# Moving the rope, the normalisation and p_lo to other tiles in an attention kernel on eight cores

## The chip, the cores and the metric

One Trainium2 chip with eight cores; each core computes one of eight images and none waits for another. The metric is the device time of the slowest core in microseconds, the median of several executions. Each core has five engines, each working through its own queue in the order of the program: TensorE (PE) multiplies, VectorE (DVE), ScalarE (ACT) and GpSimd (POOL) work elementwise, SyncE (SP) issues DMAs. They meet only through semaphores.

## The reference, cut to what matters

```python
def _L0_conv_ref(x, rope, qkv_w, qkv_b, proj_w, proj_b):     # x: (8, 32, 32, 768)
    qkv = jnp.einsum('bnc,cd->bnd', x.reshape(B, N, C), qkv_w) + qkv_b
    q, k, v = qkv.reshape(B, N, 3, nh, hd).transpose(2, 0, 3, 1, 4)   # nh = 12, hd = 64
    q = _apply_rope_cat(q, rope)                             # t * cos + _rot_half(t) * sin
    k = _apply_rope_cat(k, rope)
    attn = jax.nn.softmax(jnp.einsum('bhqd,bhkd->bhqk', q * SCALE, k), axis=-1)
    out = jnp.einsum('bhqk,bhkd->bhqd', attn, v)
    return jnp.einsum('bhwc,cd->bhwd', out.transpose(0, 2, 1, 3).reshape(B, H, W, C), proj_w) + proj_b

x = x + _L0_conv_ref(_gn(x), ...)                            # _gn: group norm over 32 groups
```

## The kernel before, in words

An image has N = 1024 tokens and C = 768 channels. The twelve heads are taken as six pairs of two (2 x 64 rows fill the 128 partitions). Every fp32 operand of a matmul is split into a high part and a low part, so each product is made of three, or of two.

The main loop goes over the pairs `p`, and within a pair over 32 tiles `i`: two heads x two halves of the queries x eight key tiles of 128; eight tiles make a unit. For each tile TensorE makes the scores two tiles ahead (L1058, L1059), ScalarE takes the exponential twice (L611 into `p_hi`, L612 into `st`), VectorE takes the difference (`p_low`, L804, into `p_lo`), and TensorE multiplies both by v (`values`: L1071 with p_hi, L1077 with p_lo). GpSimd adds up p_hi for the denominators (`add_up`, L523, L528, L536), and splits that sum (`split_sum`, L541, after ScalarE's L677). At odd tiles with i % 8 = 1 `split_sum` comes first, and then the `add_up` of the next two tiles.

In the same loop the next pair `e = p + 1` is prepared between the tiles: TensorE projects q, k and v (L996), ScalarE evacuates them with the bias (L625), SyncE turns the halves of q and k by DMA (`rotate`, four DMAs a half, L350), GpSimd multiplies by cos and sin (`rope`, L508, L509), VectorE adds the two products (`rope_add`, L810), ScalarE rounds (`round_qk`, L636, into `q_hi` or `k_hi`), VectorE takes the low part (`qk_lo`, L814), and SyncE spreads them over the operand tiles (`spread`). v is transposed on TensorE; ScalarE takes its high part (L643), VectorE its low part (`v_lo`, L818). The weights are loaded (`load_w`, L338) and split (L591 on ScalarE, L793 on VectorE).

Where in a pair each of these steps stands is written out by hand in tables that map a tile to steps: `ROPE` for GpSimd, `ROPE_ADD`, `LOW` and `SPLIT_W` for VectorE, `ROUND` for ScalarE (L69 to L78). Each engine's loop looks them up tile by tile, so the tables are the order of its queue. SyncE's order is that of the lines L410 to L467.

The denominators are brought into columns (`sums_to_columns`), inverted on VectorE (`reciprocals`), and spread over the partitions (`spread_reciprocals`, its second DMA into `recip_b`). GpSimd multiplies `att` by them (`normalise`, L552), the previous pair's second head at tile 22 and the own first head at tile 31; it counts in `att_done`. In the last pair, which prepares nothing, ScalarE and VectorE split `att` of the finished pairs (L681, L856), GpSimd splits the projection's weights (L571), and the output projection starts (L1014).

Of the kernel before, what the change touches and what calls it, by code (L numbers as in the profile page):

```python
# [12 lines left out]
N, C, H = 1024, 768, 12  # L13
D = C // H
# [53 lines left out]

SPLIT_W = {5: "k", 13: "v", 28: "q"}  # L69
FIRST_SPLIT_W = {6: "v", 28: "q"}  # L70
ROPE = {7: [("q", 0)], 8: [("q", 1)], 14: [("k", 0), ("k", 1)]}
ROPE_ADD = {10: [("q", 0)], 11: [("q", 1)], 19: [("k", 0), ("k", 1)]}
ROUND = {14: "q", 20: "k"}
LOW = {16: "q", 20: "k"}


RECIPROCALS = {11: -1, 24: 1}
NORMALISE = {22: -1, 31: 1}  # L78


LAST_UNIT = PAIRS * UNITS - 1
# [93 lines left out]
def build(nc, xT, wqkv, bqkv, ropeT, wp, bp, out):  # L175
# [12 lines left out]
    with ExitStack() as ctx:  # L188
# [134 lines left out]
        def sum_chain(unit):  # L323


            half = unit % HALVES
            if unit >= (PAIRS * 2 - 1) * HALVES:
                return PAIRS * 2 - 1, slice(0, D), slice(0, Q)
            return unit // HALVES, slice(0, P), slice(0, N)
# [4 lines left out]
        def _(sp):  # L334
            def load_w(o, e):

                sp.wait_ge(wlo_done, W_AT[o, e])
                sp.dma_start(w_raw[:], w_v[e, "qkv".index(o)]).then_inc(w_load, 16)  # L338
# [39 lines left out]
            def spread_reciprocals(unit):  # L378
                n, rows, cut = sum_chain(unit)
                part = slice(unit // 2 % 2 * D, unit // 2 % 2 * D + D)  # L380
                sp.wait_ge(recip_done, n + 1)
                sp.dma_start(rd[cut].rearrange("(p j) -> p j", j=KT), cols_inv[rows, :]).then_inc(rd_store, 16)
                sp.wait_ge(rd_store, n * 16 + 16)
                if n >= 2:

                    sp.wait_ge(att_done, n - 1)
                sp.dma_start(recip_b[part, cut],
                             rd[cut].rearrange("(o n) -> o n", o=1).to_broadcast([D, cut.stop - cut.start])).then_inc(rb_load, 16)

# [20 lines left out]
            for p in range(PAIRS):  # L410
                e, nxt = p + 1, p < LAST
                if p:

                    sp.wait_ge(st_done, p * TILES)
                for o in "qk" if p else "k":
                    spread(p, 1, o)
                if nxt:
                    if p:
                        load_w("k", e)
                    load_w("v", e)  # L420
                else:
                    for t in range(len(wp_raw), CT):
                        sp.wait_ge(wplo_done, t - len(wp_raw) + 1)
                        sp.dma_start(wp_raw[t % len(wp_raw)], wp_v[t]).then_inc(wp_load[t % len(wp_raw)], 16)

                    sp.wait_ge(wplo_done, len(wp_raw))
                    for c in range(2):
                        sp.dma_start(res[c], res_v[c]).then_inc(res_load[c], 16)
                if p:
                    sums_to_columns(p * UNITS - 1)  # L430
                if nxt:
                    for half in range(HALVES):
                        rotate(e, "q", half)
                else:
                    for c in range(2, CT):
                        if c == 2:
                            sp.wait_ge(x_done, X_AT["tr", LAST, 1] + 1)
                        elif c == 3:
                            for h in range(2):
                                sp.wait_ge(set_load[h]["q"], PAIRS * SET["q"])  # L440
                                sp.wait_ge(kb_load[h], PAIRS * 16)
                        elif c == 5:
                            sp.wait_ge(wplo_done, CT)
                        sp.dma_start(res[c], res_v[c]).then_inc(res_load[c], 16)
                if p:
                    spread_reciprocals(p * UNITS - 1)
                if nxt and e + 1 < PAIRS:
                    load_w("q", e + 1)
                if nxt:
                    rotate(e, "k", 0)  # L450
                sums_to_columns(p * UNITS)
                if nxt:
                    rotate(e, "k", 1)

                    sp.wait_ge(st_done, p * TILES + TILES // 2)
                    spread(e, 0, "q")
                if nxt:
                    spread(e, 0, "k")
                sums_to_columns(p * UNITS + 1)
                if nxt:  # L460
                    if e == LAST:

                        sp.wait_ge(wlo_done, len(W_ORDER))
                        for t in range(len(wp_raw)):
                            sp.dma_start(wp_raw[t], wp_v[t]).then_inc(wp_load[t], 16)
                spread_reciprocals(p * UNITS + 1)
                sums_to_columns(p * UNITS + 2)  # L467
# [9 lines left out]
        def _(pool):  # L477
# [62 lines left out]
                pool.wait_ge(sumhi_done, unit + 1)  # L540
                g.tensor_tensor(sum_lo[:], acc_sum[:], sum_hi[:], ALU.subtract).then_inc(sumlo_done, 1)  # L541

            def normalise(unit):
                n, _, cut = sum_chain(unit)
                part = slice(unit // 2 % 2 * D, unit // 2 % 2 * D + D)

                pool.wait_ge(rb_load, n * 16 + 16)
                pool.wait_ge(u_free, unit + 1)
                for j in range(cut.stop // Q):
                    cols_j = slice(j * Q, j * Q + Q)  # L550
                    out_att = att[part, unit // UNITS, cols_j]
                    m = g.tensor_tensor(out_att, out_att, recip_b[part, cols_j], ALU.mult)  # L552
                m.then_inc(att_done, 1)
                if part.start:

                    pool.wait_ge(att_done, n + 1)


            pool.wait_ge(gn_dve, 5)
# [1 line left out]
            for p in range(PAIRS):  # L561
                e, nxt = p + 1, p < LAST
                for i in range(TILES):
                    if i % KT == 1 and p * UNITS + i // KT:
                        split_sum(p * UNITS + i // KT - 1)
                    if i % 2 and i + 1 < TILES and p * UNITS + (i + 1) // KT < LAST_UNIT:
                        add_up(p, i + 1)
                    if p == LAST:
                        for t in WP_SPLIT.get(i, ()):
                            pool.wait_ge(wphi_done, t + 1)  # L570
                            g.tensor_tensor(xn_lo[:, t * C:t * C + C], wp_raw[t % len(wp_raw)], xn_hi[:, t * C:t * C + C],  # L571
                                            ALU.subtract).then_inc(wplo_done, 1)
                    if nxt:
                        for job in ROPE.get(i, ()):
                            rope(e, *job)
                    if i in NORMALISE and p * UNITS + NORMALISE[i] > 0:
                        if NORMALISE[i] < 0:

                            pool.wait_ge(fold_done, p * UNITS + 3)
                        normalise(p * UNITS + NORMALISE[i])  # L580
            normalise(LAST_UNIT - 1)

            pool.wait_ge(atthi_done, 2 * LAST + 1)
            g.tensor_tensor(att_lo(LAST, 0), att[:, LAST, 0:Q], att_hi(LAST, 0), ALU.subtract).then_inc(lastlo_done, 1)
# [2 lines left out]
        def _(act):  # L587
# [137 lines left out]
            for p in range(PAIRS):  # L725
                e, nxt, made, turned_v = p + 1, p < LAST, evacuations(p), transposes(p)
                splits = SPLIT_W if p else FIRST_SPLIT_W
                for i in range(TILES):
# [25 lines left out]
                    if p == LAST:  # L754
                        if i == 0:

                            act.wait_ge(x_done, X_AT["v", LAST, 1] + 1)
                        for t in WP_SPLIT.get(i, ()):
                            act.wait_ge(wp_load[t % len(wp_raw)], 16 * (t // len(wp_raw)) + 16)
                            a.copy(xn_hi[:, t * C:t * C + C], wp_raw[t % len(wp_raw)]).then_inc(wphi_done, 1)  # L760
                        if i == ATT_LATE:

                            act.wait_ge(st_done, LAST * TILES + TILES // 2)
                        for t in ATT_SPLIT.get(i, ()):

                            act.wait_ge(att_done, 2 * t + 2)
                            split_att(t)
            act.wait_ge(pv_done, PAIRS * TILES)
            act.wait_ge(u_free, LAST_UNIT)
# [2 lines left out]
            act.wait_ge(fold_done, LAST_UNIT)  # L772
            for part, cut in quarters:
                a.copy(last_low[part, :], u2[D:P, cut]).then_inc(lastlow_done, 1)
            act.wait_ge(att_done, 2 * LAST + 2)
            split_att(LAST, [0])
            act.wait_ge(lastatt_done, 2)
            split_att(LAST, [1])
# [2 lines left out]
        def _(dve):  # L781
# [139 lines left out]
            for p in range(PAIRS):  # L921
                e, nxt, turned_v = p + 1, p < LAST, transposes(p)
                splits = SPLIT_W if p else FIRST_SPLIT_W
                for i in range(TILES):
                    if i % KT == 0 and p * UNITS + i // KT:
                        unit_sum(p * UNITS + i // KT - 1)
                    if i in turned_v:
                        v_lo(*turned_v[i])
                    for j in y_jobs_at(p, i):
                        if j[0] == "max":  # L930
                            maximum(j)
# [1 line left out]
                        reciprocals(LAST_UNIT - 1)  # L933
                    if i < TILES - 2 or nxt:
                        p_low(p + (i + 2) // TILES, (i + 2) % TILES)
                    if nxt and i in splits and (splits[i], e + (splits[i] == "q")) in W_AT:
                        split_next(splits[i], e + (splits[i] == "q"))
                    if nxt:
                        for job in ROPE_ADD.get(i, ()):
                            rope_add(e, *job)  # L940
                    if nxt and i in LOW:
                        qk_lo(e, LOW[i])
                    if i in RECIPROCALS and p * UNITS + RECIPROCALS[i] > 0:
# [304 lines left out]
```

## Time and profile before

| what | value |
|---|---|
| runs (us) | 531.15, 531.07, 530.38; median 531.07 |
| profiled execution, its time | 531.23 us |
| its span, slowest core (3) | 529.5 us (all cores: 525.3 to 529.5) |
| PE busy | 477.8 us (90%) |
| DVE, POOL, ACT busy | 420.1 (79%), 360.4 (68%), 348.7 us (66%) |
| mean DMA rate | 92 GB/s |

The span is counted from the first to the last instruction of a core; the execution's time is 1.7 us longer. The pairs take some 70 us each; in front of them stand the group norm and the first projections, behind them the rest of the output projection. In rows of the trace the numbers ahead of an instruction are its start and its length in us; "x2" joins two that follow each other; in brackets stand the idle time of the engine ahead of it and what ended that. In lists of waits stand the total, how many times, and the longest.

### The profile page before, as it was taken

How to read it: one execution, taken by the hardware profiler on the slowest of the kernel's cores; microseconds unless marked ns; L12 is line 12 of the kernel's file. 1: busy time of each engine (PE TensorE's matmuls, PEld its weight loads, DVE VectorE, ACT ScalarE, POOL GpSimd, SP SyncE). 2: the span in 40 equal slices, each digit the busy share in tenths (PEclk: the TensorE clock that was granted, in tenths of full speed). 3: DMA queues.
4: the chain of work that ended last, by engine and by line, in shares of the span. 5: the costliest groups of instructions: out<-in, count | busy, mean ns of one | idle time of the engine just before them, and what ended most of it. 6: DMA issues, size and time to landing. Idle time of an engine off the chain costs nothing.

```text
span 529.5 us, 7023 instructions; the slowest of 8 cores (525.3 to 529.5 us)
## 1 busy us (share of the span) xinstructions
PE 477.8 (90%) x2086; PEld 371.6 (70%) x2086; DVE 420.1 (79%) x625; ACT 348.7 (66%) x606; POOL 360.4 (68%) x271
## 2 busy tenths in 40 slices
PE   0399999989999999999899999999999728999997
PEld 0288578666887777887778877788777416877785
DVE  5666579988788988779888898878898798575665
ACT  0442368878778687877788697777877928454630
POOL 5100039997769998698998599986989964535620
PEclk9999999999999999999999999999999958999999
DMA  8626721330622335214324235062145632200006
GB/s 208 199 59 141 177 71 30 81 81 21 151 70 71 87 74 121 79 40 121 71 61 110 71 89 121 21 150 70 42 107 172 132 127 107 72 4 1 20 12 238
DMA packets 24229, 48.72 MB, mean 92 GB/s; under 512 B 9344, under 2 KB 9344, under 8 KB 24192
## 3 DMA queue, kind: packets, MB, share of 16 engines
q1 hardware_dynamic: 24192, 48.28, 35.3%
q8 instruction: 17, 0.28, 0.2%
q14 instruction: 20, 0.16, 0.1%
HBM read 19.80 MB, written 3.19 MB: 43 GB/s over the span
## 4 chain that ended last, share of the span: by engine, by line
PE 66%; DVE 12%; issue 9%; ACT 8%; DMA 3%; POOL 1%; SPq 1%; ACTq 0%; DVEq 0%; POOLq 0%
PE bx L996 16%; PE by L1101 7%; PE bx L1014 7%; PE u L1077 6%; PE st L1058 6%; PE st L1059 6%; PE u L1071 6%; PE st L996 4%; DVE maxes L825 3%; DMA att<-xT 2%; ACT st L612 2%; DVE p_lo L804 2%; DVE raw_k L810 2%; PE by L1107 2%; PE st L1014 2%
## 5 line engine op out<-in xcount | busy, mean ns | idle before, releaser
L611 ACT ACTIVATE p_hi<-st 128x512 fp32r<-128x512 f32 x192 | 114.9, 598 | 86.7 <-PE st L1059 84.5
L804 DVE TENSOR_TENSOR p_lo<-st,p_hi 128x512 fp32r<-128x512 f32 x192 | 130.7, 683 | 22.6 <-ACT st L612 21.8
L528 POOL TENSOR_TENSOR acc<-acc,p_hi 128x512 f32<-128x512 f32 x92 | 126.5, 1396 | 27.8 <-ACT p_hi L611 23.1
L825 DVE TENSOR_REDUCE maxes<-by 128x1 f32<-128x512 f32 x192 | 124.7, 683 | 25.3 <-PE by L1101 25.2
L612 ACT ACTIVATE st<-st 128x512 f32<-128x512 f32 x192 | 114.5, 596 | 0.0
L523 POOL TENSOR_TENSOR acc<-p_hi 128x512 f32<-128x512 f32 x46 | 62.9, 1386 | 49.3 <-ACT p_hi L611 49.3
L1077 PE MATMUL u<-p_lo,vs 128*128 128x512 f32 x192 | 77.9, 406 | 5.2 <-DVE p_lo L804 3.7
L1071 PE MATMUL u<-p_hi,vs 128*128 128x512 f32 x192 | 77.7, 405 | 1.5 <-issue 1.5
L1058 PE MATMUL st<-qa,ka 128*128 128x512 f32 x192 | 76.2, 397 | 2.6 <-ACT qb L649 2.6
L1101 PE MATMUL by<-ka,qa 128*128 128x512 f32 x184 | 65.2, 408 | 13.6 <-DVE maxes L825 13.1
L1059 PE MATMUL st<-qb,kb 128*128 128x512 f32 x192 | 75.7, 394 | 0.0
L996 PE MATMUL bx<-xn_hi,w_hi 128*128 128x512 f32 x174 | 68.5, 394 | 0.2 <-DVE w_lo L793 0.2
L996 PE MATMUL bx<-xn_lo,w_hi 128*128 128x512 f32 x174 | 68.3, 392 | 0.0
L996 PE MATMUL bx<-xn_hi,w_lo 128*128 128x512 f32 x174 | 68.2, 392 | 0.0
L1101 PEld LDWEIGHTS by<-ka,qa 128*128 128x128 f32 x184 | 35.0, 190 | 28.5 <-DVE maxes L825 20.8
L1077 PEld LDWEIGHTS u<-p_lo,vs 128*128 128x128 f32 x192 | 36.7, 191 | 18.4 <-DVE p_lo L804 7.6
L541 POOL TENSOR_TENSOR sum_lo<-acc_sum,sum_hi 128x512 fp32r<-128x512 f32 x23 | 31.1, 1351 | 22.1 <-ACT sum_hi L677 21.8
L1058 PEld LDWEIGHTS st<-qa,ka 128*128 128x128 f32 x192 | 36.4, 190 | 11.8 <-issue 4.7
L1071 PEld LDWEIGHTS u<-p_hi,vs 128*128 128x128 f32 x192 | 36.6, 191 | 9.6 <-issue 3.2
L1059 PEld LDWEIGHTS st<-qb,kb 128*128 128x128 f32 x192 | 36.4, 189 | 8.0
L996 PEld LDWEIGHTS bx<-xn_hi,w_hi 128*128 128x128 f32 x174 | 32.7, 188 | 8.6 <-ACT raw_k L625 0.7
L996 PEld LDWEIGHTS bx<-xn_hi,w_lo 128*128 128x128 f32 x174 | 32.7, 188 | 7.1
(211 smaller groups left out, 802.8 us busy)
## 6 DMA issues: line engine op xcount, KB each, us to landing
w_raw<-wqkv SPq DMA_DIRECT2D x16, 384.0 KB, 3.7
ka<-k_hi SPq DMA_DIRECT2D x24, 256.0 KB, 4.3
att<-xT SPq DMA_DIRECT2D x6, 512.0 KB, 9.4
rot<-raw_q SPq DMA_DIRECT2D x48, 64.0 KB, 2.0
qa<-q_hi SPq DMA_DIRECT2D x12, 256.0 KB, 3.0
qb<-q_hi SPq DMA_DIRECT2D x12, 256.0 KB, 3.7
qa<-raw_q SPq DMA_DIRECT2D x12, 256.0 KB, 4.3
kb<-raw_k SPq DMA_DIRECT2D x12, 256.0 KB, 4.4
```

The lines of the kernel that those rows point to most:

```text
L523: m = g.tensor_tensor(acc[:, j], p_hi[:, j], p_hi[:, 2 + j], ALU.add)
L528: m = g.tensor_tensor(acc[:, j], acc[:, j], p_hi[:, 2 * r + j], ALU.add)
L611: a.activation(p_hi[:, k], st[:, n % ST], ACT.Exp, scale=SCALE).then_inc(hi_done, 1)
L612: a.activation(st[:, n % ST], st[:, n % ST], ACT.Exp, scale=SCALE).then_inc(exp_done, 1)
L804: v.tensor_tensor(p_lo[:, n % (KT // 2)], st[:, n % ST], p_hi[:, i % KT], ALU.subtract).then_inc(lo_done, 1)
L825: v.tensor_reduce(maxes[:, i // 2, i % 2:i % 2 + 1], by[:, bank], AX.X, ALU.max, negate=True).then_inc(y_free[bank], 1)
L996: return t_.matmul(bank, wt[:, t * P:t * P + P], xt[:, t * N + half * Q:t * N + half * Q + Q], start=i == 0, stop=i == PROD - 1)
L1058: t_.matmul(st[:, n % ST], ka[h][:, key], qa[h][:, qs], start=True, stop=False)
L1059: t_.matmul(st[:, n % ST], kb[h][:, key], qb[h][:, qs], start=False, stop=True).then_inc(st_done, 1)
L1071: t_.matmul(u1[:], vs[h][:, k, 0:2 * D], p_hi[:, k], start=k == 0, stop=k == KT - 1)
L1077: t_.matmul(u2[:], vs[h][:, k, D:3 * D], p_lo[:, n % (KT // 2)], start=k == 0, stop=k == KT - 1).then_inc(pv_done, 1)
L1101: m = t_.matmul(by[:, bank], queries[:, qt * P:qt * P + P], keys[:, kh * Q:kh * Q + Q], start=True, stop=True)
```

## The change

- `ROPE`: q's halves from tiles 7 and 8 to 6 and 9; k's halves, both at tile 14 before, stand at 14 and 18. `ROPE_ADD`: q's from 10 and 11 to 8 and 11, k's, both at 19 before, stand at 17 and 19. `LOW` of k goes from tile 20 to 21.
- SyncE issues the rotation of q's first half ahead of the load of v's weights; the second half keeps its place behind the sums' columns.
- `normalise` multiplies both heads of the previous pair at tile 22, over 128 partitions, in two instructions; before there were two for each head. In the last pair the heads are still taken by themselves. `att_done` then counts pairs, and the waits on it follow.
- VectorE takes `p_low` of a tile ahead of `v_lo`, which stood before the maxima.

```diff
@@ -68,14 +68,14 @@
 
 SPLIT_W = {5: "k", 13: "v", 28: "q"}
 FIRST_SPLIT_W = {6: "v", 28: "q"}
-ROPE = {7: [("q", 0)], 8: [("q", 1)], 14: [("k", 0), ("k", 1)]}
-ROPE_ADD = {10: [("q", 0)], 11: [("q", 1)], 19: [("k", 0), ("k", 1)]}
+ROPE = {6: ("q", 0), 9: ("q", 1), 14: ("k", 0), 18: ("k", 1)}
+ROPE_ADD = {8: ("q", 0), 11: ("q", 1), 17: ("k", 0), 19: ("k", 1)}
 ROUND = {14: "q", 20: "k"}
-LOW = {16: "q", 20: "k"}
+LOW = {16: "q", 21: "k"}
 
 
 RECIPROCALS = {11: -1, 24: 1}
-NORMALISE = {22: -1, 31: 1}
+NORMALISE = 22
 
 
 LAST_UNIT = PAIRS * UNITS - 1
@@ -383,7 +383,7 @@
                 sp.wait_ge(rd_store, n * 16 + 16)
                 if n >= 2:
 
-                    sp.wait_ge(att_done, n - 1)
+                    sp.wait_ge(att_done, n // 2)
                 sp.dma_start(recip_b[part, cut],
                              rd[cut].rearrange("(o n) -> o n", o=1).to_broadcast([D, cut.stop - cut.start])).then_inc(rb_load, 16)
 
@@ -417,6 +417,7 @@
                 if nxt:
                     if p:
                         load_w("k", e)
+                    rotate(e, "q", 0)
                     load_w("v", e)
                 else:
                     for t in range(len(wp_raw), CT):
@@ -429,8 +430,7 @@
                 if p:
                     sums_to_columns(p * UNITS - 1)
                 if nxt:
-                    for half in range(HALVES):
-                        rotate(e, "q", half)
+                    rotate(e, "q", 1)
                 else:
                     for c in range(2, CT):
                         if c == 2:
@@ -540,20 +540,19 @@
                 pool.wait_ge(sumhi_done, unit + 1)
                 g.tensor_tensor(sum_lo[:], acc_sum[:], sum_hi[:], ALU.subtract).then_inc(sumlo_done, 1)
 
-            def normalise(unit):
-                n, _, cut = sum_chain(unit)
-                part = slice(unit // 2 % 2 * D, unit // 2 % 2 * D + D)
-
-                pool.wait_ge(rb_load, n * 16 + 16)
-                pool.wait_ge(u_free, unit + 1)
-                for j in range(cut.stop // Q):
-                    cols_j = slice(j * Q, j * Q + Q)
-                    out_att = att[part, unit // UNITS, cols_j]
-                    m = g.tensor_tensor(out_att, out_att, recip_b[part, cols_j], ALU.mult)
+            def normalise(pair, rows, cols):
+
+                for j in range(cols // Q):
+                    cut = slice(j * Q, j * Q + Q)
+                    out_att = att[rows, pair, cut]
+                    m = g.tensor_tensor(out_att, out_att, recip_b[rows, cut], ALU.mult)
                 m.then_inc(att_done, 1)
-                if part.start:
-
-                    pool.wait_ge(att_done, n + 1)
+
+            def normalise_pair(pair):
+
+                pool.wait_ge(rb_load, (2 * pair + 2) * 16)
+                pool.wait_ge(u_free, pair * UNITS + UNITS)
+                normalise(pair, slice(0, P), N)
 
 
             pool.wait_ge(gn_dve, 5)
@@ -571,14 +570,18 @@
                             g.tensor_tensor(xn_lo[:, t * C:t * C + C], wp_raw[t % len(wp_raw)], xn_hi[:, t * C:t * C + C],
                                             ALU.subtract).then_inc(wplo_done, 1)
                     if nxt:
-                        for job in ROPE.get(i, ()):
-                            rope(e, *job)
-                    if i in NORMALISE and p * UNITS + NORMALISE[i] > 0:
-                        if NORMALISE[i] < 0:
-
-                            pool.wait_ge(fold_done, p * UNITS + 3)
-                        normalise(p * UNITS + NORMALISE[i])
-            normalise(LAST_UNIT - 1)
+                        if i in ROPE:
+                            rope(e, *ROPE[i])
+                    if p and i == NORMALISE:
+                        normalise_pair(p - 1)
+
+            pool.wait_ge(rb_load, (2 * LAST + 1) * 16)
+            pool.wait_ge(u_free, LAST * UNITS + 2)
+            normalise(LAST, slice(0, D), N)
+            pool.wait_ge(att_done, LAST + 1)
+            pool.wait_ge(rb_load, (2 * LAST + 2) * 16)
+            pool.wait_ge(u_free, LAST * UNITS + 3)
+            normalise(LAST, slice(D, P), Q)
 
             pool.wait_ge(atthi_done, 2 * LAST + 1)
             g.tensor_tensor(att_lo(LAST, 0), att[:, LAST, 0:Q], att_hi(LAST, 0), ALU.subtract).then_inc(lastlo_done, 1)
@@ -763,7 +766,7 @@
                             act.wait_ge(st_done, LAST * TILES + TILES // 2)
                         for t in ATT_SPLIT.get(i, ()):
 
-                            act.wait_ge(att_done, 2 * t + 2)
+                            act.wait_ge(att_done, t + 1)
                             split_att(t)
             act.wait_ge(pv_done, PAIRS * TILES)
             act.wait_ge(u_free, LAST_UNIT)
@@ -772,7 +775,7 @@
             act.wait_ge(fold_done, LAST_UNIT)
             for part, cut in quarters:
                 a.copy(last_low[part, :], u2[D:P, cut]).then_inc(lastlow_done, 1)
-            act.wait_ge(att_done, 2 * LAST + 2)
+            act.wait_ge(att_done, LAST + 2)
             split_att(LAST, [0])
             act.wait_ge(lastatt_done, 2)
             split_att(LAST, [1])
@@ -924,8 +927,6 @@
                 for i in range(TILES):
                     if i % KT == 0 and p * UNITS + i // KT:
                         unit_sum(p * UNITS + i // KT - 1)
-                    if i in turned_v:
-                        v_lo(*turned_v[i])
                     for j in y_jobs_at(p, i):
                         if j[0] == "max":
                             maximum(j)
@@ -933,11 +934,12 @@
                         reciprocals(LAST_UNIT - 1)
                     if i < TILES - 2 or nxt:
                         p_low(p + (i + 2) // TILES, (i + 2) % TILES)
+                    if i in turned_v:
+                        v_lo(*turned_v[i])
                     if nxt and i in splits and (splits[i], e + (splits[i] == "q")) in W_AT:
                         split_next(splits[i], e + (splits[i] == "q"))
-                    if nxt:
-                        for job in ROPE_ADD.get(i, ()):
-                            rope_add(e, *job)
+                    if nxt and i in ROPE_ADD:
+                        rope_add(e, *ROPE_ADD[i])
                     if nxt and i in LOW:
                         qk_lo(e, LOW[i])
                     if i in RECIPROCALS and p * UNITS + RECIPROCALS[i] > 0:
```

## Rows read from the trace of the kernel before

**Rows 1.** TensorE's waits over the span: line, what for; total, times, longest
```profile
PE by L1101 <- DVE maxes L825: 13.1, 5, 10.9
...
PE u L1077 <- DVE p_lo L804: 3.7, 5, 1.5
```

**Rows 2.** The waits of ScalarE and of GpSimd over the span
```profile
ACT k_hi L636 <- DVE raw_k L810: 14.5, 6, 6.9
...
POOL raw_q L508 <- DMA rot<-raw_q: 20.1, 8, 4.5
```

**Rows 3.** GpSimd's timeline, pair 1: start, length, instruction
```profile
176.68 1.29 POOL L508 TENSOR_TENSOR raw_k<-raw_k,cos 128x512 f32<-128x512 f32 x1 [0.60 <-DMA rot<-raw_k]
...
179.18 1.29 POOL L541 TENSOR_TENSOR sum_lo<-acc_sum,sum_hi 128x512 fp32r<-128x512 f32 x1
```

**Rows 4.** GpSimd's timeline ahead of the last pair
```profile
407.13 2.53 POOL L523 TENSOR_TENSOR acc<-p_hi 128x512 f32<-128x512 f32 x2
```

**Rows 5.** GpSimd's timeline, pairs 2, 3 and 4
```profile
243.68 2.51 POOL L508 TENSOR_TENSOR raw_k<-raw_k,cos 128x512 f32<-128x512 f32 x1 [0.93 <-DMA rot<-raw_k]
...
248.62 1.30 POOL L508 TENSOR_TENSOR raw_k<-raw_k,cos 128x512 f32<-128x512 f32 x1 [1.18 <-DMA rot<-raw_k]
...
251.11 1.74 POOL L541 TENSOR_TENSOR sum_lo<-acc_sum,sum_hi 128x512 fp32r<-128x512 f32 x1
...
318.27 1.29 POOL L508 TENSOR_TENSOR raw_k<-raw_k,cos 128x512 f32<-128x512 f32 x1
...
388.44 1.29 POOL L508 TENSOR_TENSOR raw_k<-raw_k,cos 128x512 f32<-128x512 f32 x1 [1.32 <-DMA rot<-raw_k]
```

**Rows 6.** VectorE's timeline, pairs 2, 3 and 4
```profile
249.93 3.48 DVE L810 TENSOR_TENSOR raw_k<-raw_k,rot 128x512 f32<-128x512 f32 x2
...
254.52 2.38 DVE L814 TENSOR_TENSOR raw_k<-raw_k,k_hi 128x1024 fp32r<-128x1024 f32 x1 [0.52 <-ACT k_hi L636]
256.82 2.08 DVE L804 TENSOR_TENSOR p_lo<-st,p_hi 128x512 fp32r<-128x512 f32 x3
...
320.45 2.60 DVE L810 TENSOR_TENSOR raw_k<-raw_k,rot 128x512 f32<-128x512 f32 x2
...
390.82 2.41 DVE L810 TENSOR_TENSOR raw_k<-raw_k,rot 128x512 f32<-128x512 f32 x2
```

**Rows 7.** ScalarE's timeline, pair 2, tile 23
```profile
255.01 0.59 ACT L612 ACTIVATE st<-st 128x512 f32<-128x512 f32 x1
```

**Rows 8.** VectorE's timeline, pair 1
```profile
179.23 3.49 DVE L810 TENSOR_TENSOR raw_k<-raw_k,rot 128x512 f32<-128x512 f32 x2
```

**Rows 9.** GpSimd's timeline, pair 0
```profile
86.83 1.29 POOL L508 TENSOR_TENSOR raw_q<-raw_q,cos 128x512 f32<-128x512 f32 x1
...
104.44 2.28 POOL L509 TENSOR_TENSOR rot<-rot,sin 128x512 f32<-128x512 f32 x1
```

**Rows 10.** ScalarE's timeline, pair 0
```profile
88.59 0.61 ACT L677 CAST sum_hi<-acc_sum 128x512 fp32r<-128x512 f32 x1
```

**Rows 11.** VectorE's timeline, pair 0
```profile
109.88 2.84 DVE L810 TENSOR_TENSOR raw_k<-raw_k,rot 128x512 f32<-128x512 f32 x2
```

**Rows 12.** SyncE's timeline, pair 2: the DMA issues of k's rotation
```profile
239.45 1.75 SPq L350 DMA_DIRECT2D rot<-raw_k  x3
```

**Rows 13.** VectorE's timeline, pair 2: the split of v's weights
```profile
236.94 2.05 DVE L793 SCALAR_TENSOR_TENSOR w_lo<-w_raw,rstd,w_hi 128x768 fp32r<-128x768 f32 x1 [0.87 <-ACT w_hi L591]
```

**Rows 14.** Groups of instructions: busy us, mean ns, then idle us ahead
```profile
L552 POOL TENSOR_TENSOR att<-att,recip_b 64x512 f32<-64x512 f32 x23 | 30.1, 1327 | 8.6 <-DMA recip_b<-reciprocals 8.2
```

**Rows 15.** VectorE's timeline, tile 29 of pair 4 and the last pair
```profile
412.31 0.69 DVE L818 TENSOR_TENSOR vs<-bx,vs 128x512 fp32r<-128x512 f32 x1 [2.03 <-ACT vs L643]
...
422.05 10.56 DVE L856 TENSOR_TENSOR w_hi<-att,xn_hi 128x512 fp32r<-128x512 f32 x1
```

**Rows 16.** GpSimd's timeline, last pair
```profile
420.59 1.84 POOL L571 TENSOR_TENSOR xn_lo<-rot,xn_hi 128x768 fp32r<-128x768 f32 x1
...
429.58 2.48 POOL L528 TENSOR_TENSOR acc<-acc,p_hi 128x512 f32<-128x512 f32 x2
```

## The prediction, made before the changed kernel ran

> **What bounds the kernel now.** I read the page first: TensorE is busy for nine tenths of the span, and at most stretches of it the matmuls follow one another without a gap. Then TensorE's waits [rows 1]: what a change at this place can win or lose are the 13.1 us on the maxima of VectorE, 10.9 of them in one stall of the last pair, and the 3.7 us on p_lo, five stalls of at most 1.5, one in each pair that prepares a next one. The waits of ScalarE and GpSimd [rows 2] say what feeds them: ScalarE waits 14.5 us for the rope's sum of k (L636), and GpSimd 20.1 us for the rotated q, at most 4.5 at once.
>
> The p_lo stalls all stand at tile 23, and the timelines of pair 2 show the chain into them. GpSimd ends the rope of k's second half at 251.11, where L541 starts [rows 5]. VectorE's sum of k ends at 249.93 + 3.48 = 253.41 [rows 6], ScalarE rounds k and then makes the exponentials of tile 23, whose second ends at 255.60 [rows 7]; p_lo(23) starts behind the low part of k at 256.82 [rows 6], and TensorE waits for it. All four engines work in the order of the program, so a delay of the sum's end moves TensorE by as much.
>
> A second thing is seen in these rows: a VectorE operation that reads two SBUF tiles lets the running GpSimd instruction end, and then the next one of GpSimd is stretched. L810 takes 3.49 for two [rows 8], 1.74 each, where two that find GpSimd free would take about 0.6 each (0.69 for one such product of the same size with a PSUM input [rows 15]); L541 lasts 1.74 beside it and 1.29 by itself [rows 5, 3], so GpSimd pays 0.45 a turn.
>
> **The change part by part.**
>
> *The rope of k's second half, from tile 14 to 18.* At odd tiles GpSimd adds up p_hi. In the new order the split of the sum row (L541) and two L523 (tile 17) stand ahead of this rope, where they stood behind it: 1.26 (start to start in rows 3) + 2.53 [rows 4] = 3.79. Their inputs are there by then. Moreover the sum of k's first half (new at tile 17) stretches one of them: 0.45. Against that stands idle time that GpSimd had ahead of this rope, waiting for the rotation by DMA: 0.60 in pair 1 [rows 3], 1.18, 0 and 1.32 in pairs 2, 3 and 4 [rows 5]. VectorE then has one sum left behind the rope, not two. Before, from the rope's end (2.50 after its start [rows 3]) to the end of both sums there passed 182.72 - 179.18 = 3.54 in pair 1 [rows 8, 3] and 2.30, 2.28, 2.29 in pairs 2 to 4 [rows 5, 6]. Now I take 1.8: one turn of 1.74 and a semaphore's delay. Bounds of it: 0.6, if the sum gets through at once, and 3.5, if it loses a turn.
> So the sum's end moves by 3.79 + 0.45 - idle - before + 1.8: pair 1: 6.04 - 0.60 - 3.54 = +1.90; pair 2: 6.04 - 1.18 - 2.30 = +2.56; pair 3: 6.04 - 0 - 2.28 = +3.76; pair 4: 6.04 - 1.32 - 2.29 = +2.43.
>
> *Low part of k (L814) from tile 20 to 21.* It stood between tile 23's exponentials and p_lo(23): 256.82 - 255.60 = 1.22 in pair 2 [rows 6, 7], where L814 takes 2.38. Behind p_lo(23) it frees this much; I take 1.22 for pairs 2 to 4 (same order, same stall) and nothing in pairs 0 and 1, where p_lo was not held up there. Pairs 2, 3, 4: +1.34, +2.54, +1.21. In pair 3 GpSimd came to k late and without idle; with the earlier rotation of q it comes sooner and will wait as in pair 2, so I take the middle of 1.3 and 2.5: +1.9.
>
> *Pair 0.* GpSimd comes to the rope of q's second half at 86.83 [rows 9]; that rope now stands at tile 9 behind L541, which needs sum_hi, ready at 88.59 + 0.61 = 89.20 [rows 10]: 2.37 idle, and nothing up to k has slack. Then the 3.79: the rope's end goes from 104.44 + 2.28 = 106.72 [rows 9] to 112.88, and one turn as above gives 114.7, against 109.88 + 2.84 = 112.72 [rows 11]: +1.95.
>
> Sum of the five pairs: 1.95 + 1.90 + 1.34 + 1.9 + 1.21 = +8.3.
>
> *Rotation of q ahead of the load of v's weights.* It takes the GpSimd idle of up to 4.5 four times [rows 2] away. What it can give the end is GpSimd's earlier arrival at k; there it waits for the rotation of k, 0.93 in pair 2 [rows 5], whose DMAs are issued at 239.45 [rows 12], behind the load of q's weights, which waits for VectorE's split of v that ends at 236.94 + 2.05 [rows 13]. None of this moves. Four DMA issues pass the load of v's weights, whose split comes seven tiles later: hidden. The split of v, which also waits for GpSimd's turns, may be through one instruction earlier when GpSimd stands elsewhere: between 0 and 1.25, half: -0.6.
>
> *Normalise.* Two instructions over 128 rows take the place of four over 64 at 1.33 each (30.1 us for 23 [rows 14]): about 2.6 us of GpSimd fewer in each pair, but at tiles 22 and 31, where GpSimd has idle time behind it and no one waits: 0. The new wait is on SyncE: the reciprocals' second DMA now waits for the whole previous pair. Behind it in that queue stand the next sum's columns, whose inputs come a unit of eight tiles after the last, and normalise needs two instructions: 0, and 2.6 (those two) in one pair if they were late.
>
> *p_lo ahead of v's low part.* At tile 29 VectorE idles 2.03 before L818 [rows 15], and p_lo fits in; TensorE does not wait for p_lo there: 0. In the last pair the gain ends in the long stall below, whose end GpSimd sets: -0.2.
>
> *The long stall.* TensorE's 10.9 us wait [rows 1] is VectorE's L856, which begins at 422.05 and lasts 10.56 [rows 15]: it gets through only when GpSimd runs dry at 429.58 + 2.48 = 432.06 [rows 16]. The work of GpSimd there doesn't change: 0.
>
> Total: +8.3 - 0.6 - 0.2 = +7.5. The profiled execution took 531.23 (span 529.5 and 1.7 around it), so 538.7; it stood 0.16 above the median of 531.07, so the forecast is 538.6.
>
> **The rivals.**
> *B, the sum slips in.* If k's second sum gets the turn right behind the rope each time, one instruction of 1.25 is saved in each of five pairs: 538.6 - 6.25 = 532.35. For it: in pairs 2 to 4 both sums were through 2.3 after the rope. Against: L541 followed the rope without a gap each time.
>
> *C, the p_lo stalls go: faster.* The rope of k may come early enough that the exponentials of tile 23 don't wait for it. GpSimd gets its 4.5 us before each q rope back; if this, and not the DMA of k's rotation, decided when k is done, all of the 3.7 us [rows 1] vanish: 527.4 (526 to 530). It decides from the point where the rope of k ends at or before its old end. Pair 3 speaks for it, where GpSimd found k's rotation waiting; against it, pairs 1, 2 and 4, where GpSimd waited for the DMA [rows 3, 5], and the 3.79 that now stands ahead.
>
> *D, the long stall goes.* VectorE's L856 asked 0.38 before the running L571 (420.59 + 1.84 [rows 16]) ended at 422.43, and was passed over; every L810 got its turn at the next end. If L856 asks at another phase, as p_lo's new place and the later pairs bring about, it may get through at that first end, and 9 or 10 of the 10.9 us go: 538.6 - 9 = 529.6. The Trainium skill, page "SBUF — State Buffer", section "SBUF: two separate sides", calls the pair of ports shared by the two engines an exclusive lock that whichever starts first holds for the whole instruction. The turns of 1.74 agree; the 10.56 us do not, since by the rule L856 would have had the lock at 422.43. Against D: all eight cores show the stall.
>
> *E, it does nothing:* the p_lo stalls keep their size, since what is moved lies beside TensorE's work: 531.
>
> **How the numbers follow.** Forecast 0.50, with its own range of 534.5 (turns at once in two pairs, no late GpSimd in pair 3) to 541.5 (one more turn lost, no earlier split of v, 2.5 in pair 3); B 0.10, C 0.20, D 0.14, E 0.06. The range that leaves 2 in 10 out goes from 527.5 into C to 541.5. About 0.2% (530.0 to 532.1) is what a measurement tells from no change. Faster: C 0.19 and D 0.10 = 0.29. Same: E 0.06, D and B 0.05 = 0.11. Slower: 0.60.
>
> **What would show it.** Right: on GpSimd L541 and two L523 between the two halves of k's rope; ScalarE's wait for the sum of k (14.5) grown by about 8 and TensorE's wait for p_lo (3.7) too; GpSimd's wait for the rotated q nearly gone; L856 still 10.5. Wrong: a p_lo wait that shrinks (C), or an L856 of 1 to 2 us (D).

## The result and the profile after

The changed kernel takes 535.72 us (median of 4 runs, 535.24 to 536.77) against 530.73 for the kernel before on the same chip (529.78 to 531.15): a ratio of 1.0098, 95% interval 1.0078 to 1.0118, 5.0 us slower. The forecast was 538.6. The sign was as forecast, and the loss lies where it was forecast; but that loss came out larger, and a stall that the forecast held fixed went, so the nearness of the total is in part luck. The lengths of the stages show it.

A stage is taken here from the start of L1077 at tile 10 of a pair to that of the next pair, so each holds one tile 23; pair 4's is cut at tile 28, and the next one runs to tile 16 of the last pair and holds the long stall. Each number is the mean of the profile's cores, in us, worked out from those starts. On the chip of k_back, k_only, low20 and gate, four of the experiments below, one die stood at a lower clock throughout, in the kernel before too, so the times of these four are read on cores 0 to 3, the other die.

| kernel | pair 0 | pair 1 | pair 2 | pair 3 | pair 4 | sum | into the last pair |
|---|---|---|---|---|---|---|---|
| before | 67.78 | 70.84 | 71.07 | 69.71 | 38.67 | 318.07 | 63.49 |
| changed | 69.69 | 73.00 | 72.82 | 72.81 | 40.43 | 328.75 | 57.33 |

The five pairs lose 10.7, the last pair gives 6.2 back; what lies ahead and behind stays within 0.1. So the pairs lost more than the 8.3 forecast for k, and the long stall, for which 0 was forecast, went.

TensorE's waits of the changed kernel (line, what for; total, times, longest), the answer to [rows 1]:

```profile
PE u L1079 <- DVE p_lo L807: 7.6, 11, 0.9
PE by L1103 <- DVE maxes L828: 6.3, 7, 2.9
...
PE by L1109 <- DVE neg_m L835: 2.7, 4, 1.5
```

The wait for p_lo has doubled, from 3.7, and comes eleven times instead of five; the longest wait for the maxima is 2.9, not 10.9. The wait for neg_m, the maxima's result, has grown from 0.7 to 2.7: VectorE makes the sum of k's first half when it should take the maxima (best1 below, which moves that sum alone, shows this wait too).

The waits of ScalarE and GpSimd, the answer to [rows 2]:

```profile
ACT k_hi L639 <- DVE raw_k L813: 20.5, 6, 5.3
...
POOL sum_lo L541 <- ACT sum_hi L680: 57.8, 19, 8.4
...
POOL raw_k L508 <- DMA rot<-raw_k: 10.5, 4, 3.6
```

ScalarE waits 6.0 longer for the sum of k (about 8 was foretold). GpSimd no longer waits for the rotated q (20.1 before) but stands at L541 for 57.8 us, where it stood 21.8 before: the time won has become idle time at the next in-order step. And it waits for the rotation of k, 10.5 where it was 4.7.

GpSimd in pair 2 of the changed kernel, the answer to [rows 5] (start, length, instruction, idle ahead):

```profile
248.12 1.29 POOL L508 TENSOR_TENSOR raw_k<-raw_k,cos 128x512 f32<-128x512 f32 x1 [3.32 <-DMA rot<-raw_k]
249.37 2.27 POOL L509 TENSOR_TENSOR rot<-rot,sin 128x512 f32<-128x512 f32 x1
251.60 1.29 POOL L541 TENSOR_TENSOR sum_lo<-acc_sum,sum_hi 128x512 fp32r<-128x512 f32 x1
252.85 2.98 POOL L523 TENSOR_TENSOR acc<-p_hi 128x512 f32<-128x512 f32 x2
255.79 1.29 POOL L508 TENSOR_TENSOR raw_k<-raw_k,cos 128x512 f32<-128x512 f32 x1
```

Here is the price: L541 and two L523 stand between the halves of k's rope, 2.98 instead of 2.53 because VectorE took its turn. Then VectorE and ScalarE, and TensorE at tiles 22 and 23:

```profile
258.44 1.70 DVE L813 TENSOR_TENSOR raw_k<-raw_k,rot 128x512 f32<-128x512 f32 x1 [2.40 <-POOL rot L509]
...
262.36 0.69 DVE L807 TENSOR_TENSOR p_lo<-st,p_hi 128x512 fp32r<-128x512 f32 x1 [1.62 <-ACT st L615]
```

```profile
260.17 1.05 ACT L639 CAST k_hi<-raw_k 128x1024 fp32r<-128x1024 f32 x1 [3.34 <-DVE raw_k L813]
```

```profile
260.80 0.50 PE L1079 MATMUL u<-p_lo,vs 128*128 128x512 f32 x1 [0.83 <-DVE p_lo L807]
...
263.11 0.50 PE L1079 MATMUL u<-p_lo,vs 128*128 128x512 f32 x1 [0.65 <-DVE p_lo L807]
```

VectorE waits 2.40 for the rope and then for one turn (1.70; 1.74 in [rows 6]), ScalarE 3.34, and TensorE at both tiles. The last pair of the changed kernel, on VectorE and on GpSimd, the answers to [rows 15, 16]:

```profile
431.50 1.49 DVE L859 TENSOR_TENSOR w_hi<-att,xn_hi 128x512 fp32r<-128x512 f32 x1
```

```profile
430.57 1.86 POOL L570 TENSOR_TENSOR xn_lo<-rot,xn_hi 128x768 fp32r<-128x768 f32 x1
432.37 1.74 POOL L541 TENSOR_TENSOR sum_lo<-acc_sum,sum_hi 128x512 fp32r<-128x512 f32 x1
```

L859 (L856 before) gets its turn at the end of the running instruction, and L541 is stretched. On all eight cores L859 lasts 1.45 to 1.49, where L856 lasted 10.54 to 10.56. Of the signs that the prediction named for being right only this one, L856 still at 10.5, did not come.

### The profile page after: what moved, and what is told of

Its sections match the earlier page's. It is cut to its first block, busy times and chain, and to the rows that moved or that the text cites. A ratio compares the mean times of both kernels' runs of the same rounds, so it can differ in the third digit from the quotient of the medians.

```text
span 533.5 us, 7002 instructions; the slowest of 8 cores (529.8 to 533.5 us)
## 1 busy us (share of the span) xinstructions
PE 481.4 (90%) x2086; PEld 370.1 (69%) x2086; DVE 415.8 (78%) x625; ACT 348.9 (65%) x606; POOL 346.5 (65%) x261
## 4 chain that ended last, share of the span: by engine, by line
PE 50%; POOL 14%; DVE 12%; issue 10%; ACT 7%; DMA 4%; SPq 2%; ACTq 0%; DVEq 0%; POOLq 0%
PE bx L998 10%; PE bx L1016 7%; PE by L1103 5%; PE u L1079 4%; PE st L1060 4%; PE st L998 4%; PE st L1061 4%; PE u L1073 4%; POOL acc L523 4%; POOL rot L509 3%; DVE maxes L828 3%; DMA att<-xT 2%; ACT p_hi L614 2%; ACT st L615 2%; DVE w_lo L796 2%
## 5 line engine op out<-in xcount | busy, mean ns | idle before, releaser
L528 POOL TENSOR_TENSOR acc<-acc,p_hi 128x512 f32<-128x512 f32 x92 | 130.2, 1437 | 20.6 <-ACT p_hi L614 17.7
L523 POOL TENSOR_TENSOR acc<-p_hi 128x512 f32<-128x512 f32 x46 | 61.0, 1347 | 49.4 <-ACT p_hi L614 49.4
L1079 PE MATMUL u<-p_lo,vs 128*128 128x512 f32 x192 | 78.6, 409 | 9.7 <-DVE p_lo L807 7.6
L541 POOL TENSOR_TENSOR sum_lo<-acc_sum,sum_hi 128x512 fp32r<-128x512 f32 x23 | 30.1, 1311 | 57.8 <-ACT sum_hi L680 57.8
L1079 PEld LDWEIGHTS u<-p_lo,vs 128*128 128x128 f32 x192 | 36.6, 190 | 25.1 <-DVE p_lo L807 13.2
```

The source lines that it names most:

```text
L523: m = g.tensor_tensor(acc[:, j], p_hi[:, j], p_hi[:, 2 + j], ALU.add)
L528: m = g.tensor_tensor(acc[:, j], acc[:, j], p_hi[:, 2 * r + j], ALU.add)
L1079: t_.matmul(u2[:], vs[h][:, k, D:3 * D], p_lo[:, n % (KT // 2)], start=k == 0, stop=k == KT - 1).then_inc(pv_done, 1)
```

## The experiments

"Stages" are the sum of the five pairs and the stretch into the last pair, as in the table (318.07 and 63.49 before; 328.75 and 57.33 changed).

**k_back**: the change without its edits of k.

```diff
-ROPE = {..., 14: ("k", 0), 18: ("k", 1)}
-ROPE_ADD = {..., 17: ("k", 0), 19: ("k", 1)}
+ROPE = {..., 14: both halves of k}
+ROPE_ADD = {..., 19: both halves of k}
-LOW = {16: "q", 21: "k"}
+LOW = {16: "q", 20: "k"}
```

> The changed kernel with both halves of k's rope at tile 14, both sums at 19 and k's low part at 20 again; all else stays changed. Theory 1 (the five pairs lose some 10 us to the late second half of k): the five pairs are back at 70 us each, TensorE's wait for p_lo back near 3.7 us, so 535.7 - 10 = 525.7 if the long stall of the last pair stays away, and about 534 if it returns. Rival (the pairs lose it to the rope of q or to p_lo's new place): the pairs keep their 72 us, 535.7.

Stages 319.46 and 57.07. All but 1.4 of the 10.7 is gone, TensorE's wait for p_lo is back at 4.0 (core 3), and the long stall stays away. The span of cores 0 to 3 is 522.7 to 525.1.

**k_only**: the kernel before with nothing but those edits.

> The kernel before with nothing but k's halves split: rope at 14 and 18, sums at 17 and 19, low part at 21. Theory 1: each of five pairs longer by about 2 us, 530.7 + 10 = 541 if the long stall stays in the last pair, 535 if it goes. Rival: within 1 us of 530.7.

Stages 328.44 and 57.75: the edits of k alone cost 10.4, and with them alone the long stall goes too. The rival theory, that the loss comes from q's tiles or p_lo's place, falls.

**low20**: the changed kernel with `LOW` of k at 20.

> The changed kernel with k's low part back at tile 20. Theory 1: it stands between the exponentials of tile 23 and p_lo(23) again, 1.2 us more in three to five pairs: 539 to 541. Rival (VectorE has room there): 535.7.

Stages 328.83 and 57.34, the same as the changed kernel: the rival is right. VectorE on core 3 shows why:

```profile
261.31 1.23 DVE L817 TENSOR_TENSOR raw_k<-raw_k,k_hi 128x1024 fp32r<-128x1024 f32 x1 [0.51 <-ACT k_hi L639]
262.45 0.68 DVE L807 TENSOR_TENSOR p_lo<-st,p_hi 128x512 fp32r<-128x512 f32 x1
```

The low part of k (L817 here, L814 before) takes 1.23 at the old place and fits in front of p_lo(23), as GpSimd stands idle for 0.65 there. Before it took 2.38 [rows 6]: it asked as one GpSimd instruction ended and the next followed without a gap, and had to wait that one out.

**gate**: the kernel before with a gap in GpSimd's work at tile 1 of the last pair.

```diff
+                    if (p, i) == (LAST, 1):
+                        pool.wait_ge(attlo_done, 2)
                     if i % KT == 1 and p * UNITS + i // KT:
                         split_sum(p * UNITS + i // KT - 1)
```

> The kernel before, but GpSimd waits at tile 1 of the last pair, ahead of L541, until VectorE has taken both low parts of the first att block (L856). Theory 1 (L856 is kept out by GpSimd's instructions following each other without a gap): L856 lasts about 1 us and not 10.56, TensorE's wait of 10.9 shrinks to 2 or 3, 530.7 - 8 = 522.5. Rival (L856 is long for another reason): it stays above 5 us, 530 or more.

Stages 318.10 and 56.81. VectorE and GpSimd, core 3:

```profile
421.22 0.89 DVE L858 TENSOR_TENSOR w_hi<-att,xn_hi 128x512 fp32r<-128x512 f32 x1
```

```profile
422.79 1.29 POOL L541 TENSOR_TENSOR sum_lo<-acc_sum,sum_hi 128x512 fp32r<-128x512 f32 x1 [1.23 <-DVE w_lo L858]
```

1.23 us of idle GpSimd buys 6.7 us: L856 had been kept out by GpSimd's instructions, as held. The cores' spans are 519.3 to 523.1.

**phase_late** and **phase_early**: L856 asks later, or sooner, in the kernel before.

```diff
# phase_late
+                            if t == 0:
+                                v.memset(stats[:], 0.0)
                             att_low(t)
# phase_early, at tile 1 of the last pair
+                    if (p, i) == (LAST, 1):
+                        att_low(0)
                     if i < TILES - 2 or nxt:
                         p_low(p + (i + 2) // TILES, (i + 2) % TILES)
```

> The kernel before with a short fill of an idle tile on VectorE ahead of the first L856, so that it asks some 0.1 to 0.2 us later against GpSimd's L571. Theory (whether L856 is kept out hangs on the instant at which it asks): it gets through at the end of the running L571, 1 to 2 us, and the execution loses 5 to 7 us. Rival (it is kept out by the run of GpSimd's instructions, whenever it asks): 10 us again.

> The kernel before with the two L856 of the first att block ahead of the p_lo of that tile, so that the first asks some 0.6 us earlier, 0.9 to 1.0 ahead of L571's end, as it does in the changed kernel. Theory (the instant decides): it gets through at that end, 1.5 us, and the execution loses 5 to 7 us. Rival: 10 us again.

phase_late: 10.43 to 10.48 on seven cores, 0.73 on core 2. phase_early: 11.08 to 11.16 on all eight. So VectorE's own instant does not decide by itself: in phase_early L856 asked at 420.32, 0.94 ahead of the end of L571 (419.42 + 1.84), and was kept out; in the changed kernel it asked 0.93 ahead and got through. In phase_late one kernel shows both. On core 2 sum_hi (L677) ends at 421.32, 1.48 ahead of L541's start; on core 3 at 418.07, 1.55 ahead. This lead of ScalarE over GpSimd goes with the outcome on every core of the kernels without a gap at L541 or at the second L571: kept out at 1.51 to 1.63 (30 cores), through at 1.38 to 1.48 (34 cores). Core 2 differs in a second thing: its L856 asked 0.17 ahead of L571's end, on the other cores 0.23 to 0.29 ahead.

**gate_soft** and **gate_pre**: is it what L541 waits for?

```diff
# gate_soft
+                    if (p, i) == (LAST, 1):
+                        pool.wait_ge(atthi_done, 1)
# gate_pre, ahead of L571
+                            if t == 1:
+                                pool.wait_ge(sumhi_done, LAST * UNITS)
                             pool.wait_ge(wphi_done, t + 1)
```

> The kernel before, in which GpSimd's L541 at tile 1 of the last pair waits in addition for ScalarE's first high part of att (L681), which ends some 0.5 us after sum_hi and 1.05 us ahead of L541's start: no idle time is added. In the runs so far L856 was kept out for 10 us wherever sum_hi ended 1.51 us or more ahead of L541, and got through wherever it ended 1.48 or less ahead. Theory 3 (what releases GpSimd's next instruction, if it comes early in the running one, keeps VectorE out): L856 gets through at L571's end, 0.8 us, TensorE's wait of 10.9 falls to 2 or 3, 530.5 - 7 = 523.5. Rival (that instant only goes along with the cause): 10 us again, 530.5.

> The kernel before, in which GpSimd's second L571 of the last pair waits for sum_hi too, so that what L541 waits for is there before that L571 begins; it begins some 0.2 us later. If the release has to come within a short time behind the start of the running instruction, L856 gets through (0.8 us); if any early release keeps it out, 10 us again.

gate_soft: 530.38 us, ratio 1.0005 (0.9992 to 1.0017); 10.52 to 10.60 on seven cores, and 0.75 on core 7, the only one where sum_hi ends 1.42 ahead (and L856 asks 0.19 ahead of the end, elsewhere 0.33 to 0.40). Theory 3 falls: a later release of L541 changes nothing; the instant only goes along with the cause. gate_pre: 525.0 in one run, and L856 through on all eight cores in 1.20 to 1.22. But its wait opened a gap in GpSimd's work, 0.25 to 0.42 (core 3):

```profile
418.88 1.83 POOL L573 TENSOR_TENSOR xn_lo<-rot,xn_hi 128x768 fp32r<-128x768 f32 x1 [0.42 <-ACT sum_hi L679]
```

So it doesn't tell a window for the release from the gap, one instruction earlier, that moves GpSimd against ScalarE. It does show that the lead is no rule by itself: sum_hi ends 1.86 to 1.89 ahead of L541 here, L541 follows without a gap, and L856 gets through.

**rot_gate, norm_gate, plo_gate**: the gate, and one of the other parts of the change each.

> The kernel before with the wait of gate, and of the change only the earlier rotation of q with q's rope at tiles 6 and 9 and its sums at 8 and 11. Theory (k decides, and k waits for its own rotation): pairs as in gate, 67.8, 70.5, 71.0, 69.9 and 38.7 us, within 0.5 each. Rival (the change's loss comes from q's tiles): pairs near 72.

> The kernel before with the wait of gate, and of the change only the normalisation of both heads at tile 22 with its wait on SyncE. Theory (no one waits for it): the pairs as in gate, 67.8, 70.5, 71.0, 69.9 and 38.7, within 0.5 each; the last pair up to 1 shorter, as GpSimd has two instructions fewer ahead of it. Rival (SyncE is held up): a pair longer by 1 to 3.

> The kernel before with the wait of gate, and of the change only p_lo ahead of v's low part and of the maxima. Theory: pairs as in gate within 0.3 each, the head of the last pair at most 1 shorter. Rival (the maxima come later and TensorE's L1101 waits for them): 0.5 to 1 longer in each pair.

Sums of the five pairs 319.06, 317.68 and 317.30, against 318.10 in gate, and the last stretch 56.5 to 57.6 in all three. The earlier rotation costs about 1.0, in pairs 0 (68.39 against 67.77) and 3 (70.64 against 69.92), a little over the 0.5 that its theory allowed; the other two gain 0.4 and 0.8, near what cores differ by. The shorter last pair that was expected of norm_gate and plo_gate did not come: 57.6 and 57.2, against 56.8 in gate. Their times: 525.15 (one run), 0.9903 (0.9866 to 0.994) and 0.9875 (0.9849 to 0.9902) of the kernel before, nearly all of it the gate's.

**best1**: the gate, and only the sum of k's first half moved.

```diff
-ROPE_ADD = {..., 19: [("k", 0), ("k", 1)]}
+ROPE_ADD = {..., 17: [("k", 0)], 19: [("k", 1)]}
```

> The kernel before with the wait of gate and with the sum of k's first half at tile 17, both ropes of k at tile 14 and the second sum at 19. Theory (behind the rope's end only one sum and one turn are left): the sum of k ends 1.7 us sooner in pair 1 and 0.5 sooner in pairs 2 to 4, so 2 to 3 us under gate. Rival (the earlier sum lengthens the rope of k by its own turn of 0.45, and VectorE's maxima wait behind it): within 1 us of gate.

524.69 us, ratio 0.9886 (0.9856 to 0.9916): faster than both kernels, by the gate. Of the 2 to 3 us under gate the five pairs show 0.7 (317.43), and the last stretch is 1.1 longer (57.95), so the rival is right. TensorE's waits on the slowest core say what became of the gain in the pairs:

```profile
PE by L1109 <- DVE neg_m L834: 3.6, 4, 1.2
PE u L1079 <- DVE p_lo L806: 1.9, 3, 0.9
```

In the mean of the cores the wait for p_lo falls from 3.2 in gate to 1.2, as expected; the wait for neg_m rises from 1.4 to 3.6, as the rival said. The 1.1 of the last stretch lies elsewhere: on all eight cores TensorE's granted clock is 0.5, the lower of its two levels (1.2 of 2.4 GHz), for 3.4 us that begin at 438.3 to 440.8, and in gate on core 0 (441.4). These cores take 57.8 to 58.1. Gate's other three have such a stretch some 20 us sooner only, at 417.7 to 420.7, and take 56.4 to 56.5. Why the clock falls at the later place is not shown.

## Why the prediction came out as it did

*k's second half.* Right in kind: k_only shows that the edits of k make the loss. Of these, low20 takes the low part back and changes nothing, and best1 moves the first sum alone and the pairs don't grow; the rope of the second half at tile 18 is what is left. Forecast and measured, pair by pair: 1.95 and 1.91, 1.90 and 2.16, 1.34 and 1.75, 1.9 and 3.10, 1.21 and 1.76. In pair 0 the two parts show by themselves: k_only 1.29, rot_gate 0.61. Up to tile 23, where the forecast's chain ends, the pairs lose 1.94, 2.12, 1.18, 2.51 and 1.12, so the chain was sized well but for pair 3. There the middle was the wrong choice: GpSimd did come sooner and waits 3.3 for k's rotation, but it begins k's first half 14.7 us behind tile 10, as before, so nothing came back, and the upper bound of 2.5 was right. What is left over in pairs 2, 3 and 4, some 0.6 each, is for the most part a second wait that was not priced, 0.48 at tile 24, the first of the next unit:

```profile
267.61 0.50 PE L1079 MATMUL u<-p_lo,vs 128*128 128x512 f32 x1 [0.20 <-DVE att L842]
```

There TensorE needs the finished unit's sum (L842), which VectorE makes behind copies of ScalarE. In pair 2 L1079 of tile 24 comes 4.50 behind that of tile 23, and came 4.01 behind it before (261.56 - 257.55), though the matmuls between are the same.

*Low part of k.* The 1.22 came: from the end of k's sum to p_lo(23) there pass 2.22 in pair 2 (262.36 - 260.14), where 3.41 passed (256.82 - 253.41). But it came not from the move: in the new order L817 meets at most the last 0.2 us of a GpSimd instruction, and at tile 20 it would have cost nothing either (low20). And 0.48 of it is lost again at tile 24. From the start of ScalarE's rounding of k to the end of the unit's sum (L839, L842 in the changed kernel) there passed 7.37 in pair 2 and pass 7.38, so L814 never delayed this path, and it moves with the sum of k in full; in pairs 0 and 1, for which no 1.22 was counted, tile 24 adds 0.1 at most. The size was right at tile 23, and the reason wrong.

*Rotation of q.* Forecast -0.6, measured +1.0 by itself. Of this the 0.6 of pair 0 was counted in that pair's term; beside k it adds nothing else, as the changed kernel is 0.6 longer than k_only in pair 0 and within 0.2 of it in the others. The step that failed is the split of v, which was to come sooner and bring k forward: GpSimd came earlier and stood still at L541, and the DMA issues of k's rotation, which stand behind that split in SyncE's queue, came 10.6, 10.8 and 10.6 us behind tile 10 in pairs 1 to 3, and at 10.7, 10.7 and 9.95 before.

*Normalise and p_lo.* 0 and -0.2 were forecast; -0.4 and -0.8 in the pairs, little more than the spread.

*The long stall.* This term failed: 0 forecast, 6.2 won. It rested on the step that GpSimd's work there doesn't change, and the part on normalise, that GpSimd has idle time behind it at tile 31. Ahead of the last pair it had none: in the kernel before (core 3) the two L552 of tile 31 ran without a gap into the two L571, and these into L541. In the changed kernel (core 4) the L552 are gone from there, and GpSimd stands idle ahead of the first of the two:

```profile
416.31 2.51 POOL L552 TENSOR_TENSOR att<-att,recip_b 64x512 f32<-64x512 f32 x2
418.79 1.83 POOL L571 TENSOR_TENSOR xn_lo<-w_raw,xn_hi 128x768 fp32r<-128x768 f32 x1
```

```profile
428.78 1.85 POOL L570 TENSOR_TENSOR xn_lo<-w_raw,xn_hi 128x768 fp32r<-128x768 f32 x1 [4.20 <-ACT xn_hi L763]
```

That idle time stands on all 32 cores of the changed kernel, k_back, k_only and low20 (1.7 to 4.6 us), and on all of them L856 got through. On the 32 cores of the kernel before, phase_late, phase_early and gate_soft there is none, and L856 was kept out on 30. The edits of k bring it by themselves, and so does that of normalise: k_only has 1.7 with the L552 still in place, and norm_gate 2.5 to 2.7. In the four kernels with it, GpSimd starts the splits on ScalarE's signal, and ScalarE's lead at L541 is 1.38 to 1.45 each time. This goes along with the outcome; no run adds that idle time alone, and two cores got through without it.

Rival D, with 0.14, had named what happened, L856 through at the first end; but it laid this to the instant at which VectorE asks, which phase_early refutes. It was set against the forecast as another case, where both came together, and it priced the stall at 9, where 6.2 came: TensorE's waits for the maxima there fall by 7.4 only, from 11.8 to 4.4 in the mean, and its other waits there grow by 1.4. The Trainium skill, page "SBUF — State Buffer", section "SBUF: two separate sides", lets the holder keep the shared ports for its whole instruction. The 1.49 us of L859 agree with that, and with a handover at its end; the 10.5 us of the kernel before agree only if GpSimd's next instruction took the ports first at eight ends in a row, and no run here shows why it did. L856 waits for a semaphore of ScalarE alone (L855), so here VectorE and GpSimd meet without one. What decides is open: not VectorE's instant alone, not the release of L541, not ScalarE's lead by itself. A gap in GpSimd's work, at L541 or one or two instructions ahead of it, went with a short L856 on every core that was read.

So +10.7 - 6.2 = +4.5 in the spans' mean, where +7.5 was forecast: had the stall stayed, the total would have stood 3 above the forecast.

## What to carry to other kernels

In an in-order queue, ask of every step that moves what it now stands behind: k's second half, placed four tiles on, took three instructions in front of it and gave each pair 2 us more, and the earlier q only turned one idle time into another. Where a VectorE operation with two SBUF inputs stands beside a gap-free run of GpSimd, a stall of eight instructions can come or go with a tenth of a microsecond, as it did here; then a stall that comes or goes is no merit of the edit, and a wait of 1.2 us that opens a gap is worth more than the edit. Before a forecast holds a stage fixed, look whether an engine enters it without a gap, and whether the change takes work from just ahead of it. Read the time stage by stage before a verdict: here two changes of opposite sign stood behind one number.

## What was unexpected of the hardware

Two kernels showed both outcomes of the long stall within one execution: 10.4 to 10.6 us on seven cores and 0.73 or 0.75 on the eighth (phase_late and gate_soft). In both, the eighth core differed by a tenth of a microsecond: ScalarE's lead over GpSimd was 1.48 or less against 1.51 or more, and L856 asked 0.17 or 0.19 us ahead of the running instruction's end against 0.23 or more. Between kernels neither decides: phase_early was kept out when it asked 0.9 ahead, where the changed kernel got through, and gate_pre got through at a lead of 1.9.
